# Two small corner loads of each channel pair issued from GpSimd's queue instead of ScalarE's

**Profile.** One profiled execution on the slowest core, in us unless ns is written; L12 is line 12 of the kernel. 1 busy time (PEld: TensorE's weight loads), 2 busy tenths in 40 slices (PEclk: granted clock), 3 DMA queues, 4 the chain that ended last, 5 costly groups with the idle time before them and its releaser, 6 DMA issues.

```text
span 1267.0 us, 18192 instructions; the slowest of 8 cores (1247.1 to 1267.0 us)
## 1 busy us (share of the span) xinstructions
PE 1013.5 (80%) x6364; PEld 743.8 (59%) x6364; DVE 999.9 (79%) x2053; ACT 720.9 (57%) x756; POOL 557.7 (44%) x528
## 2 busy tenths in 40 slices
PE   3666666676676766676668999999999999999867
PEld 1232222333232323233238999999999999999834
DVE  7877777777787777777784888779988889989896
ACT  3555556555565556566565666556666666555535
POOL 6777778777787878888770000000000000000065
PEclk9889888888888888989897999999999999999989
DMA  6999999999989999999978888876666666666457
GB/s 186 315 316 321 302 316 309 303 315 306 312 289 319 324 313 308 322 319 330 325 283 241 277 269 268 266 241 225 226 224 226 224 225 225 225 225 225 145 206 307
DMA packets 110473, 345.44 MB, mean 273 GB/s; under 512 B 35536, under 2 KB 55376, under 8 KB 102192
## 3 DMA queue, kind: packets, MB, share of 16 engines
q1 hardware_dynamic: 97040, 338.52, 80.3%
q0 software_dynamic: 7936, 4.66, 1.8%
q10 hardware_dynamic: 5408, 1.12, 0.5%
HBM read 228.56 MB, written 115.61 MB: 272 GB/s over the span
## 4 chain that ended last, share of the span: by engine, by line
PE 50%; DMA 34%; DVE 5%; POOL 4%; ACT 3%; issue 2%; ACTq 1%; SPq 0%; POOLq 0%; DVEq 0%
PE psum L489 37%; DMA taps_x_kept_then_mixture<-in_x 31%; PE psum L457 11%; POOL taps_x_kept_then_mixture L541 4%; DMA n_conv_then_y_then_x_own<-conv_scratch 2%; ACT n_conv_then_y_then_x_own L613 2%; DVE taps_x_kept_then_mixture L868 1%; DVE psum L866 1%; DMA taps_x_kept_then_mixture<-in_x_last_col 1%; ACTq L325 1%; DVE taps_x_kept_then_mixture L828 1%; ACT taps_x_kept_then_mixture L585 1%; PE psum L509 0%; PE psum L521 0%; PE psum L426 0%
## 5 line engine op out<-in xcount | busy, mean ns | idle before, releaser
L457 PE MATMUL psum<-taps_x_kept_then_mixture 128*64 128x392 f32 x2048 | 427.6, 566 | 205.5 <-POOL taps_x_kept_then_mixture L541 115.8
L489 PE MATMUL psum<-xperts_projection_linear,n_conv_then_y_then_x_own 128*128 128x196 f32 x3136 | 525.5, 331 | 7.2 <-ACT n_conv_then_y_then_x_own L632 7.2
L489 PEld LDWEIGHTS psum<-xperts_projection_linear,n_conv_then_y_then_x_own 128*128 128x128 f32 x3136 | 523.6, 191 | 8.9 <-ACT n_conv_then_y_then_x_own L632 4.8
L457 PEld LDWEIGHTS psum<-taps_x_kept_then_mixture 128*64 128x64 f32 x2048 | 182.3, 154 | 412.8 <-issue 331.4
L541 POOL COPY taps_x_kept_then_mixture<-taps_x_kept_then_mixture 16x1344 f32<-16x1344 f32 x128 | 321.3, 2510 | 117.6 <-DMA taps_x_kept_then_mixture<-in_x 116.9
L716 DVE COPY taps_x_kept_then_mixture<-taps_x_kept_then_mixture 32x2688 f32<-32x2688 f32 x128 | 202.0, 1580 | 142.1 <-DMA taps_x_kept_then_mixture<-in_x 141.7
L585 ACT ACTIVATE taps_x_kept_then_mixture<-taps_x_kept_then_mixture 16x1344 f32<-16x1344 f32 x128 | 169.2, 1322 | 204.5 <-DMA taps_x_kept_then_mixture<-in_x 202.1
L754 DVE BATCH_NORM_STATS2 ept_and_stats_then_x_own<-n_conv_then_y_then_x_own 128x6 f32<-128x392 f32 x512 | 252.4, 556 | 11.0 <-ACT n_conv_then_y_then_x_own L613 7.1
L568 POOL TENSOR_TENSOR ept_and_stats_then_x_own<-ept_and_stats_then_x_own,affine 128x1568 f32<-128x1568 f32 (+2 forms) x5 | 14.1, 2855 | 553.9 <-DVE shift_rest L855 553.9
L632 ACT ACTIVATE n_conv_then_y_then_x_own<-n_conv_then_y_then_x_own,affine 128x1024 f32<-128x1024 f32 (+1 forms) x198 | 232.0, 1218 | 7.4 <-DMA n_conv_then_y_then_x_own<-conv_scratch 7.3
L613 ACT ACTIVATE n_conv_then_y_then_x_own<-psum 128x1568 f32<-128x1568 f32 x128 | 188.8, 1475 | 43.9 <-PE psum L457 37.8
(11 more groups left out here) (112 smaller groups left out, 423.2 us busy)
## 6 DMA issues: line engine op xcount, KB each, us to landing
taps_x_kept_then_mixture<-in_x SPq DMA_DIRECT2D x128, 784.0 KB, 13.7
conv_scratch<-n_conv_then_y_then_x_own SPq DMA_DIRECT2D x128, 688.0 KB, 13.5
n_conv_then_y_then_x_own<-conv_scratch SPq DMA_DIRECT2D x85, 1024.0 KB, 6.6
n_conv_then_y_then_x_own<-conv_of_last_columns SPq DMA_DIRECT2D x12, 1024.0 KB, 5.3
out<-taps_x_kept_then_mixture SPq DMA_DIRECT2D x15, 784.0 KB, 3.8
conv_of_last_columns<-taps_x_kept_then_mixture SPq DMA_DIRECT2D x11, 768.0 KB, 8.8
ept_and_stats_then_x_own<-in_x_own SPq DMA_DIRECT2D x7, 784.0 KB, 6.5
taps_x_kept_then_mixture<-in_x POOLq DMA_DIRECT2D x248, 18.0 KB, 6.4
```

Source lines behind the costliest of these rows:

```text
L457: done = nc.tensor.matmul(psum[p % 2][h * POS:(h + 1) * POS, j * BANK:j * BANK + SUB], taps_at[:, block % 2, 2 * (p % BLOCK_PAIRS) + h, :] ...
L489: done = nc.tensor.matmul(unit_psum(u)[:, t, 0:COLUMNS], y[:, u % CV_SLOTS, g, t * P:(t + 1) * P], weights[:, g, :], start=g == 0, stop=g ...
```

**Starting point.**

| what | value |
|---|---|
| time, median of 3 runs (lowest to highest) | 1271.25 us (1267.08 to 1271.73) |
| span of the profiled execution, slowest of 8 cores | 1267.0 us (all cores: 1247.1 to 1267.0) |
| first to last of GpSimd's corner loads L317 | 27.0 to 649.4 us, 124 pairs |
| L317 on GpSimd, duration of one, minimum / median | 578 / 578 ns |
| L317 loads, issue to landing, median | 6.4 us |
| 500 to 650 us: busy PE, DVE, ACT, POOL | 102.90, 117.84, 90.33, 125.22 us of 150 |
| 500 to 650 us: DMA engines' busy share, GB/s | 0.97, 325 |
| 50 to 650 us: idle of GpSimd before L541, ended by the patch's landing | 112.3 us, 110 times |
| 50 to 650 us: idle of TensorE before L457, ended by GpSimd's L541 | 113.5 us, 63 times |
| 50 to 650 us: idle of TensorE before L457, ended by ScalarE's L613 | 65.4 us, 28 times |

**Computes.**

```python
x: (32, 256, 56, 56) float32
y = relu(batchnorm(depthwise_conv3x3(x, dw_w, padding=1)))      # statistics over N, H, W
q = einsum('nchw,dc->ndhw', y, proj_w) + proj_b                 # D = 64
weights = softmax(-|gamma| * dist2(q, prototypes), axis=1)      # 4 experts
mixed = einsum('neohw,nehw->nohw', einsum('nchw,eoc->neohw', y, expert_w), weights)
out = relu(batchnorm(mixed) + x)
```

**Change tried.** GpSimd begins the two corner ends of pair p+4 right behind the two bodies, in its own program order; ScalarE no longer begins them inside the loop. All four corner loads of a pair now count on the corner semaphore, and the halo semaphore counts only SyncE's two. The loads of the first four pairs stay with ScalarE. Destinations, sources and sizes are the same.

```diff
--- before.py
+++ after.py
@@ -301,7 +301,7 @@
         out_stored = sem("out_stored")
 
         N_PARAMS = 10
-        HALO_LOADS, CORNER_LOADS = 16 * 4, 16 * 2
+        HALO_LOADS, CORNER_LOADS = 16 * 2, 16 * 4
 
         def wait_cleared(engine, p):
 
@@ -318,11 +318,11 @@
                              x[p, CORNER_FROM:len(TOP), h].rearrange("o (y q) -> o y q", q=GRID_ROW)[:, 1:, N:]
                              ).then_inc(landed[s], 16)
 
-        def load_corner_ends(queue, p):
+        def load_corner_ends(queue, p, landed):
 
             s, across = p % X_SLOTS, len(TOP) // 2
-            queue.dma_start(x_ring[CORNER_LAST_ROW, s, :, DOWN:COLS - N], x_last_row[p, across - 2:across, :, N:]).then_inc(halo_in[s], 16)
-            queue.dma_start(x_rows[CORNER_LAST_COL, s, :, GRID_ROW - N:], x_last_col[p, SIDE:]).then_inc(halo_in[s], 16)
+            queue.dma_start(x_ring[CORNER_LAST_ROW, s, :, DOWN:COLS - N], x_last_row[p, across - 2:across, :, N:]).then_inc(landed[s], 16)
+            queue.dma_start(x_rows[CORNER_LAST_COL, s, :, GRID_ROW - N:], x_last_col[p, SIDE:]).then_inc(landed[s], 16)
 
         def load_last(queue, p):
 
@@ -558,6 +558,7 @@
                 nc.gpsimd.tensor_copy(kept_columns(p)[:, 0], stage[:, p % STAGE_SLOTS, SENT:COLS]).then_inc(kept_copied, 1)
                 if p + X_SLOTS < PAIRS:
                     load_corner(pool, p + X_SLOTS, corner_in)
+                    load_corner_ends(pool, p + X_SLOTS, corner_in)
 
 
             pool.wait_ge(split_done, 1)
@@ -590,7 +591,7 @@
 
                 wait_cleared(act, p)
                 load_corner(act, p, corner_first)
-                load_corner_ends(act, p)
+                load_corner_ends(act, p, corner_first)
                 load_last(act, p)
 
             for p in range(AHEAD):
@@ -615,8 +616,6 @@
                                      ACT.Copy).then_inc(conv_kept, 1)
                 if p + AHEAD < PAIRS:
                     copy_below(p + AHEAD)
-                if p + X_SLOTS < PAIRS:
-                    load_corner_ends(act, p + X_SLOTS)
 
 
             nc.scalar.activation(root_of_one[:, :], ones[:, 0:1], ACT.Sqrt)
```

**Forecast.** GpSimd was to bound the first stage: 4.12 us plus 1.15 us of issues plus a gap, 5.32 to 5.47 us a pair, +32 to +50 us (cheaper ends +1 to +20); taken as +30 us, 1301 us, range 1276 to 1322 us.

**Effect.** Run time went up by 1.4%.

The kernel became slower: 1290.62 us against 1269.95 us for the kernel before (medians of 4 runs each), a ratio of 1.0138 with a 95% interval of [1.0092, 1.0184].

The account below looks back on a forecast made before the run.

Parts of the forecast that it names:

- GpSimd becomes the pace setter: First stage: GpSimd's 5.32 to 5.47 us a pair exceeds the 5.06 us pace, +32 to +50 us over 123 pairs.
- an end costs what a body costs: GpSimd's issues in the first stage: each added end takes 0.578 us like a body, 1.15 us a pair for two.
- The size of the pace: First stage: 4.12 us plus 1.15 us of issues plus a gap gives 5.32 to 5.47 us a pair, against 5.06.
- a cycle of 4.12 us: GpSimd's time a pair before the change, from the start of its copy to the end of its second issue.
- a gap of 0.05 to 0.2 us: GpSimd's gap before its next copy, put on top of 5.27 us to give 5.32 to 5.47 us a pair.
- the allowance for ends that cost only 0.45 us each: GpSimd's issues: cheaper ends would give a pace of 5.07 to 5.22 us a pair, +1 to +20 us.
- ScalarE's loss of two issues is worth almost nothing: ScalarE, first stage: two issues of 0.62 us each run beside its 1.32 us copy and end before it.
- The strongest way to no loss: GpSimd's ends cost some 0.35 us, ScalarE drains PSUM sooner: about 1266 us; chances: faster 0.05, within 0.5% 0.11.
- slower cores would hide part of it: Slower cores wait for DMA in part, which a GpSimd-bound pace hides; no separate size given.

**Why the prediction was right in its cause and high in its size.**

**Main cause.** The kernel got slower because GpSimd begins its transfers in line with its copies, and two more issues (0.55 and 0.61 us) filled its time for a pair of channels to 5.24 us, where the kernel before took 5.06 us and left GpSimd idle for 0.9 us of them. Proof: with nothing moved but 1.08 us of useless copies a pair added to GpSimd, the kernel took 1288.96 us against 1290.62 us for the changed one; with the two ends begun by GpSimd and its two bodies given to ScalarE in exchange, it took 1273.13 us beside 1273.1 us for the kernel before.

**That GpSimd becomes the pace setter** was right. Its wait for the patch went from 112.3 us in 600 to none, and its share of the chain of work that ended last from 4% to 37%.

**That an end costs what a body costs, 1.15 us for two,** was right: 0.55 + 0.61 = 1.16 us. The last-row end moves 3 KB in long runs, the last-column end 3.5 KB in 28 short ones and a body 18 KB, and their issues take 0.547, 0.612 and 0.59 us.

**The size of the pace was the step that failed.** The prediction added 1.15 us to a cycle of 4.12 us and put a gap of 0.05 to 0.2 us on top: 5.32 to 5.47 us, +32 to +50 us. Measured were 5.24 us with the gaps, +0.18 us a pair, and 123 x 0.176 = 21.7 us. The gap was at the low end, 0.05 us, and the 4.12 us were mis-sized: the same instructions took 4.05 us in the changed kernel (500.60 to 504.65 us), with a copy of 2.53 us in place of 2.61. The sum had taken the 2.61 us of the copy for its own time. Only 1.29 us are, and 1.32 us were spent behind VectorE's copy of the columns beside the patch, which starts on the same landing. In the changed kernel the two no longer start together; the hold is 1.22 us in the median and falls on whichever instruction of GpSimd meets VectorE's copy. With half of VectorE's copy given to ScalarE, so that it took 0.95 us instead of 1.55, the hold fell to 0.52 us and the changed kernel took 1265.66 us instead of 1290.62 us.

The stated range of 1276 to 1322 us held in part by luck. The prediction's own sum at the cost that came true began at +32 us, above the measured +21.7 us; what reached lower was the allowance for ends that cost only 0.45 us each, and they cost 0.55 and 0.61.

The Trainium skill, "SBUF — State Buffer", section "Who interferes with whom", says that a VectorE copy in a two-port mode and a GpSimd instruction exclude each other for the whole instruction, whichever came first. The traces agree in the main: over 50 to 650 us of the changed kernel GpSimd has 115 rows that are more than 0.5 us over the shortest of their kind, every one overlaps a VectorE copy, and VectorE's own copy grew from 1.55 to 2.06 us where GpSimd was there first. The hold is a little less than the overlap, though: with VectorE's copy halved it was 0.52 us where the two ran side by side for 0.84 us (500.18 to 501.02 us). The same section says that a transfer begun by GpSimd can be stalled by VectorE too, because GpSimd then lacks port time to generate its descriptors; here the issue of the last-column end (L325) took 1.87 us in place of 0.61 us at 510.43 us, with VectorE's copy from 510.61 to 512.16 us.

**That ScalarE's loss of two issues is worth almost nothing,** because they run beside its copy and end before it, was wrong, though it did no harm to the sign. With the two loads left out altogether the kernel took 1259.05 us, 1.3% under the kernel before; with the last column's end moved to GpSimd and the last row's left, 1261.68 us, 1.1% under. There is a gain, and the changed kernel cannot show it, since GpSimd's pace lies above. Its mechanism is not settled. The rows show that the issue can end after ScalarE's copy and hold the copy out of PSUM for 0.20 us (at 303.03 us of the kernel before), but such idle time is too rare there (2.5 us in 580) to explain 11 to 14 us. TensorE's wait for ScalarE's copy out of PSUM fell from 65.4 us in 580 to 39.5 us with the ends left out and 31.4 us with one moved, which fits an earlier draining; but it also fell, to 46.4 us, with the two bodies on ScalarE in place of the ends, and that kernel gained nothing (1273.13 us). Whether the number of ScalarE's issues counts, their bytes (two bodies are 36 KB, two ends 6.5 KB) or the queue that they come through, no run here tells apart.

**The strongest way to no loss** was that an end begun by GpSimd costs only 0.35 us; it cost 0.55 and 0.61. The result that it named, some 1266 us, is what came out once GpSimd was relieved: 1264.56 us with the kept columns copied by ScalarE and all four loads on GpSimd.

**That slower cores would hide part of it** was right: the spans went from 1247.1 to 1267.0 us to 1282.3 to 1288.5 us. The shortest span grew by 35 us and the longest by 21.5 us, and only the longest counts.

**What to carry to other kernels.**

Before giving an engine another transfer to begin, compare its idle time per round with the issue time: GpSimd's 0.9 us of idle held one issue of 0.6 us (with one moved, the kernel gained 1.1%), and two of 1.16 us together cost 1.4%. On GpSimd an issue stands in line with the compute, so half of a batch of loads can be a gain while the whole batch is a loss. Read an engine's duration as its own work plus what it is held by: look for the shortest row of the same line (1.29 us beside 2.61 us here), and ask what runs beside the long ones. And a new wait in the profile, such as TensorE's for the last-column load, may only be what comes second: with one end moved it was larger (61.1 us in 580, beside 42.1 us in 600 with both), and that kernel was the faster one.

**What was unexpected of the hardware.**

Half of GpSimd's copy row was no work: the same copy of 16 x 1344 values took 1.29 us alone and 2.61 us when VectorE's copy of 1.55 us began 0.1 us ahead of it. The hold is found once in every pair, in the changed kernel on this copy, on the kept columns (1.56 us beside 0.34 us) or on an issue (1.87 us beside 0.61 us), so here it moved with the order of GpSimd's work and did not go away; a shorter copy on VectorE shrank it, to 0.52 us. Issues of GpSimd's transfers cost nearly the same (0.547 to 0.612 us) whether they moved 3 KB or 18 KB.
